# Perceiver attention in units of four heads on row and column tiles of TensorE

### What does this kernel compute?

```python
NH, DH = 16, 16                                   # 16 heads of 16
h = concat([x, latents], axis=1)                  # x: 128 context rows, latents: 128 rows
q = (latents @ q_w + q_b).reshape(b, 128, NH, DH)
kv = (h @ kv_w + kv_b).reshape(b, 256, NH, DH, 2)
k, v = kv[..., 0], kv[..., 1]
attn = einsum('bkhd,bnhd->bhkn', q, k) / DH
attn = where(mask (the latents are never masked), attn, -inf)
attn = softmax(attn)
o = einsum('bhkn,bnhd->bkhd', attn, v).reshape(b, 128, 256)
o = o @ out_w + out_b + latents                   # what the changed function stores
# an RMS norm and an MLP follow, in another function
```

### What was edited?

All 16 heads stand without padding in 256 columns, and a slot becomes a unit of four heads; a batch has four units. Scores use row tiles of 32 partitions (two heads): for each head of the pair the query has the other head's rows zeroed, and the two pairs of a unit are issued in turn on different row tiles into different banks. The mask is added to the scores by a product of one row (float32r) for each pair. The values are stationary, zero-padded to 32 columns a head, and write column tiles of 32 partitions; the two units of a column group accumulate two heads into one tile, so the result arrives transposed. GpSimd normalizes the probabilities before they are transposed, from a reciprocal that VectorE takes as soon as a pair's sums are there. All projections and the input transposes share one bank J, one after the other, one step for each unit.

```diff
         allT = sb("allT", [P, KT, NK])
+        q, k, v = sb("q", [P, 2, 2, KT, P]), sb("k", [P, 2, KT, NK]), sb("v", [P, 2, 2, H, W])
+        prob, probT = sb("prob", [P, 2, 2, 2, NK]), sb("probT", [P, 2, 2, 2, 2, P])
+        negmax, rowsum, rinv = (sb(n, [P, NU, 2, 2]) for n in ("negmax", "rowsum", "rinv"))
+        attT = sb("attT", [P, KT, P])
+        mask_in, mask_bias = sb("mask_in", [P, NB * P], I32), sb("mask_bias", [P, 2, P], F32R)
+        ones, qb2, vb2 = sb("ones", [P, P], F32R), sb("qb2", [P, 2, KT]), sb("vb2", [P, 2, E])
+        J = st.enter_context(nc.psum_tensor("l2_J", [P, 512], F32))
+        S = [st.enter_context(nc.psum_tensor(f"l2_S{i}", [P, 2, NK], F32)) for i in range(4)]
         T = [st.enter_context(nc.psum_tensor(f"l2_T{i}", [P, 2, 2, P], F32)) for i in range(2)]
         A = st.enter_context(nc.psum_tensor("l2_A", [P, 512], F32))
...
             def turn_inputs(b):
                 pe.wait_ge(loaded, per_batch(b, 32, 32))
+                pe.wait_ge(v_used, per_batch(b, 1, 1))
+                for kt in range(KT):
+                    for n, rows in enumerate((ctx, lat)):
+                        last = pe.transpose(J[:, (2 * kt + n) * P:(2 * kt + n + 1) * P], rows[:, kt * P:(kt + 1) * P], ident[:])
+                last.then_inc(turned, 1)
+            def project_k(b):
+                pe.wait_ge(turned_used, per_batch(b, 1, 1))
+                for m in range(KT):
                     for kt in range(KT):
+                        last = pe.matmul(J[:, m * NK:(m + 1) * NK], w["kw"][:, kt, m * P:(m + 1) * P], allT[:, kt, :], start=(kt == 0), stop=(kt == KT - 1))
+                last.then_inc(k_ready, 1)
+            def project_q(b):
+                pe.wait_ge(k_used, per_batch(b, 1, 1))
+                for m in range(KT):
                     for kt in range(KT):
+                        last = pe.matmul(J[:, m * P:(m + 1) * P], w["qw"][:, kt, m * P:(m + 1) * P], allT[:, kt, P:NK], start=(kt == 0), stop=(kt == KT - 1))
+                last.then_inc(q_ready, 1)
+            def project_v(b):
+                pe.wait_ge(q_used, per_batch(b, 1, 1))
+                pe.wait_ge(out_used, per_batch(b, 1, 1))
+                for t in range(2):
+                    for kt in range(KT):
+                        last = pe.matmul(J[:, t * E:(t + 1) * E], allT[:, kt, t * P:(t + 1) * P], w["vw"][:, kt, :], start=(kt == 0), stop=(kt == KT - 1))
+                last.then_inc(v_ready, 1)
+            def project_out(b, new):
+                if new is not None:
+                    pe.wait_ge(q_used, per_batch(new, 1, 1))
                 else:
+                    pe.wait_ge(v_used, NB + 1)
+                    pe.wait_ge(out_used, per_batch(b, 1, 2))
+                pe.wait_ge(att_ready, per_batch(b, 1, 2))
+                for a in range(KT):
+                    last = pe.matmul(J[:, 0:E], attT[:, a, :], w["ow"][:, a, :], start=(a == 0), stop=(a == KT - 1))
+                last.then_inc(out_ready, 1)
+            def scores(b, u):
+                m, gp, p = u // 2, u % 2, parity(b)
+                if u == 0:
+                    pe.wait_ge(q_used, per_batch(b, 1, 1))
+                    pe.wait_ge(mask_set, per_batch(b, 1, 1))
+                pe.wait_ge(exp_done, per_batch(b, 2 * NU, 2 * u + 2))
+                for odd in range(2):
+                    for i in range(2):
+                        r = slice((2 * gp + i) * W, (2 * gp + i + 1) * W)
+                        pe.matmul(S[2 * gp + i][:, odd, :], q[r, p, odd, m, :], k[r, p, m, :], start=(odd == 0), stop=False, skip_group_check=True)
                 for i in range(2):
+                    r = slice((2 * gp + i) * W, (2 * gp + i) * W + 1)
+                    bias = mask_bias[r, p, :].unsqueeze(1).broadcast_to([1, 2, P])
+                    pe.matmul(S[2 * gp + i][:, :, 0:P], ones[r, :], bias, start=False, stop=True, skip_group_check=True).then_inc(scores_ready, 1)
+            def turn(b, u):
                 for i in range(2):
+                    pe.wait_ge(prob_ready, per_batch(b, 2 * NU, 2 * u + i + 1))
+                    pe.wait_ge(probT_ready[i], per_batch(b, NU, u + 1))
+                    for odd in range(2):
+                        for t in range(2):
+                            last = pe.transpose(T[i][:, odd, t, :], prob[:, u % 2, i, odd, t * P:(t + 1) * P], ident[:])
+                    last.then_inc(t_ready, 1)
+            def attend(b, u):
+                a, half = u // 2, u % 2
+                if u == 0:
+                    pe.wait_ge(v_used, per_batch(b, 1, 2))
                     pe.wait_ge(att_ready, per_batch(b, 1, 1))
                 for i in range(2):
+                    pe.wait_ge(probT_ready[i], per_batch(b, NU, u + 2))
+                for t in range(2):
+                    for j in range(4):
+                        last = pe.matmul(A[W * j:W * j + W, a * P:(a + 1) * P], v[:, parity(b), t, NU * u + j, :], probT[:, u % 2, j // 2, j % 2, t, :],
+                                         start=(half == 0 and t == 0), stop=(half == 1 and t == 1))
                 last.then_inc(pv_done, 1)
             def step(old, b, new):
+                for u in range(NU):
                     if b is not None:
+                        scores(b, u)
+                    if new is not None and u < 3:
+                        (turn_inputs, project_k, project_q)[u](new)
+                    if old is not None and u == 3:
+                        project_out(old, new)
+                    if u < 2 and old is not None:
+                        attend(old, u + 2)
+                    if u >= 2 and b is not None:
+                        attend(b, u - 2)
+                    if u >= 1 and b is not None:
+                        turn(b, u - 1)
+                    if u == 0 and old is not None:
+                        turn(old, NU - 1)
+                    if new is not None and u == 3:
+                        project_v(new)
...
+            def take_k(b):
+                dve.wait_ge(mask_loaded, 16)
+                dve.tensor_scalar(mask_bias[:, parity(b), :], mask_in[:, bass.ds(per_batch(b, P, 0), P)], 0.0, -1e30, ALU.is_equal, ALU.mult).then_inc(mask_set, 1)
+                dve.wait_ge(k_ready, per_batch(b, 1, 1))
+                dve.tensor_tensor(k[:, parity(b)], J[:].rearrange("p (m n) -> p m n", m=KT), w["kb"].unsqueeze(2).broadcast_to([P, KT, NK]), ALU.add).then_inc(k_used, 1)
+            def take_q(b):
+                dve.wait_ge(q_ready, per_batch(b, 1, 1))
+                for odd in range(2):
+                    last = dve.scalar_tensor_tensor(q[:, parity(b), odd], J[:, 0:E].rearrange("p (m t) -> p m t", m=KT), w["keep"][:, odd:odd + 1],
+                                                    qb2[:, odd, :].unsqueeze(2).broadcast_to([P, KT, P]), ALU.mult, ALU.add)
+                last.then_inc(q_used, 1)
+            def take_v(b):
+                dve.wait_ge(v_ready, per_batch(b, 1, 1))
+                for half in range(2):
+                    def part(ap):
+                        return ap.rearrange("p (s h j d) -> p s h j d", s=4, h=2, j=4)[:, :, half]
+                    to = v[:, parity(b)].rearrange("p t (a h j) d -> p (t a) h j d", a=2, h=2)[:, :, half, :, D * half:D * half + D]
+                    last = dve.tensor_tensor(to, part(J[:]), part(vb2[:].rearrange("p t e -> p (t e)")), ALU.add)
+                last.then_inc(v_used, 1)
+            def unit_max(b, u):
+                for i in range(2):
+                    dve.wait_ge(scores_ready, per_batch(b, 2 * NU, 2 * u + i + 1))
+                    dve.tensor_reduce(negmax[:, u, i, :], S[2 * (u % 2) + i][:], X_AXIS, ALU.max, negate=True).then_inc(max_ready, 1)
+            def invert(b, u, i):
+                dve.wait_ge(exp_done, per_batch(b, 2 * NU, 2 * u + i + 5))
+                dve.reciprocal(rinv[:, u, i, :], rowsum[:, u, i, :]).then_inc(rinv_ready, 1)
+            def take_turned(b, u):
+                dve.wait_ge(t_ready, per_batch(b, 2 * NU, 2 * u + 5))
+                dve.wait_ge(pv_done, per_batch(b, NU, u + 1))
+                dve.tensor_copy(probT[:, u % 2, 0], T[0][:]).then_inc(probT_ready[0], 1)
+            def take_out(b):
+                dve.wait_ge(out_ready, per_batch(b, 1, 2))
+                dve.wait_ge(resb_ready, per_batch(b, 1, 1))
+                dve.wait_ge(stored, per_batch(b, 16, 16))
+                dve.tensor_tensor(out[:], J[:, 0:E], resb[:], ALU.add).then_inc(out_used, 1)
             def step(old, b, new):
+                for u in range(NU):
                     if b is not None:
+                        unit_max(b, u)
+                        invert(b, u, 0)
+                    if u == 3 and old is not None:
+                        take_out(old)
+                    if new is not None and u == 1:
+                        take_k(new)
+                    if new is not None and u == 2:
+                        take_q(new)
+                    if u == 0 and old is not None:
```

(227 more changed lines are left out.)

59 lines of the change are left out of this document (10 added, 49 removed).

### What did one profiled run look like?

The page is one execution under the profiler, slowest core; times in us unless marked ns, Lnnn a source line. Parts: engine busy times, 40 slices in busy tenths (PEclk is TensorE's granted clock), DMA queues, the critical chain, the costliest instruction groups (busy, mean ns, idle before and its releaser), DMA issues. The chain is left out here.

```text
span 3184.5 us, 51710 instructions
## 1 busy us (share of the span) xinstructions
PE 2906.1 (91%) x18392; PEld 2392.3 (75%) x18392; DVE 1604.1 (50%) x3104; ACT 1302.4 (41%) x3946; POOL 776.7 (24%) x750
## 2 busy tenths in 40 slices
PE   5777767999999999889999987999999999999969
PEld 3565555777777777678888855889998898999846
DVE  5888883544545454444555422644444544444431
ACT  1222213555555555424444412544444444444411
POOL 2333332444444444300000000322222232221100
PEclk9889788999999999989999988999999999999989
DMA  6212211000000000000000012100000000000020
GB/s 203 52 46 57 59 40 60 6 11 5 10 9 7 9 7 8 6 13 15 13 15 15 8 63 92 53 8 27 14 14 21 8 28 14 14 14 1 21 83 30
DMA packets 65210, 93.82 MB, mean 29 GB/s; under 512 B 8706, under 2 KB 50450, under 8 KB 64019
## 3 DMA queue, kind: packets, MB, share of 16 engines
q1 hardware_dynamic: 63588, 81.27, 8.6%
q0 software_dynamic: 1456, 10.49, 0.8%
HBM read 77.06 MB, written 14.68 MB: 29 GB/s over the span
## 5 line engine op out<-in xcount | busy, mean ns | idle before, releaser
L1121 POOL TENSOR_TENSOR l_prob<-l_prob,l_rinv 128x512 f32<-128x512 f32 x256 | 263.7, 1041 | 455.9 <-DVE l_rinv L1054 455.9
L1174 ACT ACTIVATE l_prob<-l_S,l_negmax 128x256 f32<-128x256 f32 x512 | 236.5, 473 | 127.2 <-DVE l_negmax L1050 121.8
L2305 ACT ACTIVATE l_k<-l_J,columns 128x512 f32<-128x512 f32 x128 | 88.2, 689 | 354.3 <-PE l_J L1906 354.0
L932 PE MATMUL l_J<-l_z,region 128*128 128x128 f32 x1024 | 212.3, 289 | 9.8 <-DMA l_u<-ctx_dram 9.8
L2172 DVE TENSOR_TENSOR l_att_lo<-l_C,l_att_hi 128x512 fp32r<-128x512 f32 x128 | 88.5, 692 | 261.5 <-ACT l_att_hi L2326 261.5
L2319 ACT ACTIVATE l_prob<-l_S,l_negmax 128x129 f32<-128x129 f32 x512 | 182.1, 368 | 88.7 <-DVE l_negmax L2157 81.1
L1520 ACT ACTIVATE l_prob<-l_S,l_negmax 128x256 f32<-128x256 f32 x256 | 119.2, 471 | 195.8 <-DVE l_negmax L1474 195.8
L933 PE MATMUL l_J<-l_u,region 128*128 128x128 f32 x1024 | 199.2, 276 | 0.0
L1060 DVE COPY l_probT<-l_T 128x512 f32<-128x512 f32 x128 | 88.6, 692 | 213.7 <-PE l_C L972 206.3
L2152 DVE TENSOR_SCALAR l_q<-l_J,l_bqs 128x512 f32<-128x512 f32 x128 | 95.7, 748 | 163.6 <-PE l_J L1906 163.6
L1050 DVE TENSOR_REDUCE l_negmax<-l_S 128x2 f32<-128x512 f32 x256 | 164.9, 686 | 25.1 <-PE l_S L947 18.7
(11 more groups left out here) (282 smaller groups left out, 7760.8 us busy)
## 6 DMA issues: line engine op xcount, KB each, us to landing
region<-v_dram SPq DMA_DIRECT2D x32, 512.0 KB, 5.0
hidden<-l_out SPq DMA_DIRECT2D x32, 128.0 KB, 1.7
region<-l_wq_dram POOLq DMA_DIRECT2D x2, 1536.0 KB, 10.9
region<-l_wi_dram POOLq DMA_DIRECT2D x2, 1536.0 KB, 14.3
l_x<-x_dram SPq DMA_DIRECT2D x8, 256.0 KB
v_dram<-l_v SPq DMA_DIRECT2D x16, 128.0 KB, 1.9
l_x_again<-x_dram SPq DMA_DIRECT2D x8, 256.0 KB
hidden<-l_out SPq DMA_DIRECT2D x8, 256.0 KB, 5.7
```

Source lines behind the costliest of these rows:

```text
L932: pe.matmul(o, w["wq"][s][:, f0:f0 + P], z[:, p, s * P:(s + 1) * P], start=True, stop=False)
L1121: pool.tensor_tensor(pr, pr, rinv[:, n, :].unsqueeze(2).broadcast_to([P, 2, L]), ALU.mult).then_inc(prob_ready, 1)
L1174: last = act.activation(prob[:, n % 4, it, :], S[n % 2][:, it, :], ACT.Exp, bias=negmax[:, n, it:it + 1], accum_out=rowsum[:, n, it:it + 1])
```

### How fast was the old version?

| what | before |
|---|---|
| median of 3 runs | 3184.81 us |
| profiled execution | 3186.26 us, span 3184.5 us |
| TensorE busy over the span | 2906.1 us (91%), granted clock 0.956 |
| VectorE, ScalarE, GpSimd busy over the span | 1604.1, 1302.4, 776.7 us |
| mean of L1474, maximum of two heads, VectorE 128x512 | 692 ns |
| mean of the sum read behind each exponential, ScalarE | 198 ns |
| mean of L1054, reciprocal of another layer, VectorE 128x2 | 164 ns |
| mean of L1121, multiply of another layer, GpSimd 128x512 | 1041 ns |
| granted clock from 1340 to 1360 us, at this layer's start (TensorE busy 7.26 of 20 us) | 0.71 |

### What did the forecast say?

TensorE was taken to bound the layer, with a second loop close: 28.4 us a batch become 19.2, saving 9.2 us in about 15.5 batches, 142 us, less some 5 for the mask load. Predicted 3048 us, range 3010 to 3098.

### Did it help?

Run time went down by 5.5%.

The kernel with the change takes 3007.86 us (median of 4 runs, 3004.62 to 3012.68) against 3184.97 us (median of 4 runs, one more than above), a ratio of 0.9447 with the interval 0.9430 to 0.9463: 177 us less, where 137 were forecast. The profiled execution has a span of 3008.4 us (3184.5 before).

The account below looks back on a forecast made before the run.

Parts of the forecast that it names:

- TensorE sets the time: Whole layer: TensorE, busy 99.74 of 100 us at the full clock, bounds it and then needs some 18 us a batch.
- Scores: Scores on TensorE: 32 records of 256 columns stay, pairs of row tiles overlap; 3.5 to 4 us where 6.9 were.
- values: Values on TensorE: four column tiles stream 128 columns for 16, yet overlap and load narrower weights; 3.5 us for 6.5.
- mask rows: Mask rows on TensorE: they shrink, as part of 11.2 us a batch becoming about 7; no size of their own.
- Transposes: Transposes on TensorE: they stay at 3.8 us a batch.
- what is neither scores, values nor transposes of the probabilities: Rest of TensorE's batch: key and query products about -2.9, attended transposes -1.3, mask rows smaller; 11.2 us becomes about 7.
- the surcharge for a second loop: VectorE's maximum-to-reciprocal loop, about 4 us a unit, 16 to 17 a batch, adds a little to TensorE's 18: 19.2 us.
- The ends of the layer: Layer's start and end: savings counted in about 15.5 batches of 9.2 us, less some 5 us for the mask load.
- the broadcast load of the mask: Layer's start: a broadcast mask load ahead of the first inputs costs some 5 us.
- The rival that was named: TensorE: tiles do not overlap and gaps lower the clock; 24.5 us a batch become over 30, 3220 us; slower 0.03.

### Why the change made the kernel faster, and by more than was forecast

The main cause: products on different tiles of TensorE run at the same time. TensorE bounded the layer before the change (99.7% busy from 1500 to 1600 us) and does after it (98%), so its shorter batch, 28.4 us down to about 18.1, goes straight into the time. With the scores put on one row tile the kernel took 59 us longer, with the values on one column tile 73, with both, in one run, 142 of the 177 us that were gained. The remaining 35 were not tried singly. By the timelines the key and query projections, at half their width, save 2.6 us a batch or some 42 us, and of that the values and transposes, whose new form is dearer where nothing overlaps, take some back.

Point by point:

- That TensorE sets the time, and would need about 18 us a batch, was right: 17.7 us of work were measured. That the sum came out so well is in part luck, as its terms were off in both directions. Scores were put at 3.5 to 4 us and took 3.1; values at 3.5 and took 2.3, since four column tiles gave 0.036 us a record against 0.117 on one. The mask rows were to shrink and did not: 1.7 us a batch before, 1.6 after, for eight records either way, now of 256 columns instead of 128. Transposes took 4.2 where 3.8 were put, and what is neither scores, values nor transposes of the probabilities took 8.1 where about 7 were put.
- The step that failed is the surcharge for a second loop (another of the same size, the ends, follows below). The prediction found VectorE's next maximum behind the reciprocal that waits for both pairs of exponentials, about 4 us a unit and 16 to 17 a batch, and let it add to TensorE's uneven units: 19.2 us a batch instead of 18. The loop does exist, but it is shorter and it does not add. Its terms come to 3.5 us without the hops only if the read of each sum (0.198 us) is counted behind its exponential (0.471); in the trace one exponential starts 0.46 us after another, the read running beside it, which makes four of them 0.8 us shorter. The trace before the change shows the same distance (starts at 1501.21 and 1501.68 us). The loop took 3.1 to 4.0 us a unit and 13.8 a batch, and TensorE's units took 3.8 to 5.8. VectorE waited for the scores of each of the 44 units from 1400 to 1600 us, 0.54 us a unit on average, and in these eleven batches TensorE waited for no other engine. An instruction of 0.41 us put into the loop in each of the 64 units left the time at 3011.67 us against 3007.86. In each unit the longer of the two sets the time, and here that was TensorE every time. This is 18 us of the 40 that the forecast missed: each of the 15 steady batches became 10.4 us shorter, not 9.2.
- The ends of the layer were mis-sized by as much. They were counted as half a batch (4.6 us saved), less 5 us for the broadcast load of the mask. The traces show 6.8 us less up to the first scores and 10.9 less behind the last batch's first scores. At the start the key projection runs at a low granted clock (0.65 and 0.75 in those stretches after the change, 0.71 and 0.76 before it), where four records of 256 columns took 2.08 us and not 1.03, so that half the work saves about twice as much: 10.9 us with its mask rows before, 3.8 after for the keys alone. With the mask's broadcast in front of it (1 MB, 4.8 us from issue to landing) the first input transposes came 1.4 us later (10.1 instead of 8.7 us after the layer before), not 5. At the end, 7.9 of the 10.9 us lie between the first and the last scores of the last batch (17.1 us before, 9.2 after): it projects no new batch, so its units hold little but scores, values and transposes, and with the two overlaps it gains much of the 10.4 us of a steady batch. Together the ends are some 18 us of the 40; the rest is small, and 2.4 of it lies ahead of the layer.
- The rival that was named, tiles that do not overlap and a low clock from TensorE's gaps (24.5 us a batch at the full clock, over 30 at the lower one, 3220 us), did not come about: the granted clock in the layer's middle is 1.00. Even without either overlap, the kernel took 26.6 us a batch at a granted clock of 1.00, and 3150.12 us, less than before.

One small cost came in that the prediction had not seen: TensorE waits 0.5 us a batch on average for the inputs' load, which stands behind a store that is now ready late. That a load issued earlier would give this back was not tried.

### What carries over to other kernels?

When TensorE is the busy engine and its products use 32 or 16 of the 128 rows or columns, place consecutive products on different row or column tiles, even if a swap of the operands then streams eight times the columns: here it is concurrency, and not the smaller size, that pays. When you forecast a pipeline, take the longest loop for each step and do not add a shorter one to it; look at the idle time of the engine in the shorter loop instead. Price a loop by the distances between starts, on ScalarE as on TensorE, and not by the sum of durations. Count the fill and the drain apart from the steady batches, at the clock that the trace shows there.

### What did the runs show of the hardware?

Four column tiles sped 16 records up from 1.87 to 0.57 us, 3.3 times. Two row tiles sped eight records up from 1.65 to 0.78 us, 2.1 times; that is slightly over two, by distances between starts, which include whatever the change to the next form of product costs. The two mask rows took 0.40 us on two tiles and 0.51 on one, so overlap helped them far less; why was not tried.

The weight loads of the values run beside their products. TensorE's rows of one unit, loads and products, first on four column tiles and then, in the run with one, on one:

```profile
1501.61 0.38 PEld L1368 LDWEIGHTS l_A<-l_probT,l_v 128*32 128x32 f32 x16 [0.33 <-issue]
1501.61 0.64 PE L1368 MATMUL l_A<-l_probT,l_v 128*32 128x128 f32 x16
```

```profile
1504.45 1.67 PEld L1368 LDWEIGHTS l_A<-l_probT,l_v 128*32 128x32 f32 x16 [0.33 <-issue]
1504.45 1.93 PE L1368 MATMUL l_A<-l_probT,l_v 128*32 128x128 f32 x16
```

Sixteen loads with a mean of 109 ns each pass in 0.38 us on four tiles, so they overlap each other; on one tile they take 1.67 us. In both runs products are running at the same time. The Trainium skill says (TensorE: Matmul & The Clock Gate, Part 3: Packing small matmuls) that a load overlaps products in flight only where the row group differs, though the same section also lets a load into a background weight buffer go ahead of them. The values use all 128 rows, and the trace does not agree with the first of these: loads and products share the same 0.64 us on four column tiles and the same 1.93 us on one. Whether the second accounts for it, no run here shows.
